# Both edges of the expert stage of a mixture-of-experts kernel: order of gathers and stores, place of the h loads, first shared chunk in halves

### What does this kernel compute?

```python
w = weight[adapter_ids]; h = jnp.einsum('bsi,boi->bso', x, w)        # 8 batches of 256 tokens
gu_s = h @ shared_w_gate_up.T                                        # shared expert, 2 x 1024 wide
shared_out = jax.nn.silu(g_s) * u_s @ shared_w_down.T
probs = softmax(h @ gate_w.T); topk = 2 of 16 experts, values renormalized
gu = jnp.einsum('th,eih->eti', h, w_gate_up)                         # routed experts, 2 x 256 wide
act = jax.nn.silu(g) * u
out_e = jnp.einsum('eti,ehi->eth', act, w_down)
out = x + sum over the two experts of (weight * out_e) + shared_out
```

### What does the change do?

At the entry, the gather of tile 3 goes ahead of the stores of `rows_q3` 2 and 3, and the loop of gathers is shifted by one tile. The four loads of h go from ScalarE's queue near the end of the stage to the sync engine's queue, one block after each of the expert loads 3 to 6. VectorE turns h in two tile steps, not one. In the last step the first shared chunk is split in halves, the first half ahead of the activation's parts on both engines and the second half after them; TensorE waits for the first half only (`post_begun`) and for the second at k = 4. The gate product of the second feature block goes ahead of the wait for the eviction of the last tile.

```diff
-            with sp.Fori(0, FILL) as f:
+            for f in range(2):
+                loads_and_fill(f)
+            for m in range(QM):
+                sp.wait_ge(rows_out[m], 16)
+            sp.wait_ge(gu_mm, 3)
+            for j in range(BLOCKS):
+                loads_and_fill(2 + j)
+                load_hT(sp, 0, (j,))
+            with sp.Fori(2 + BLOCKS, FILL) as f:
                 loads_and_fill(f)
...
             gather_h(2, 0, 1)
+            gather_h(3, 1, 1)
             store_rows(rows_q3, acc_dram, 0, 0, (2, 3))
...
-                with pool.If(run > i):
-                    gather_h(2 * i + 3, 1, i + 1)
+                with pool.If(but2 + 1 > i):
                     gather_h(2 * i + 4, 0, i + 2)
+                    gather_h(2 * i + 5, 1, i + 2)
+            gather_h(2 * but2 + 6, 0, but2 + 3)
...
-                pe.wait_ge(w_split, c + 3)
+                if between:
+                    pe.wait_ge(post_begun, 1)
+                else:
+                    pe.wait_ge(w_split, c + 3)
                 for k in range(KT):
                     if k == 3 and between:
                         between()
+                    if k == KT // 2 and between:
+                        pe.wait_ge(w_split, c + 3)
...
+            shared_half(0, POST, 0, 1)
             pe.wait_ge(y_ev, 4 * run + 8)
             pe.sem_inc(passed, 1)
-            shared_chunk(0, 0, 0, begun=True)
+            shared_half(1, POST, 0, 0)
+            shared_half(1, POST, 0, 1)
...
# ScalarE, tile_step
-                if not last:
-                    act.wait_ge(gu_mm, s + 2)
+                act.wait_ge(gu_mm, s + 2)
+                if last:
+                    act.wait_ge(raw_in[0], 16 * (POST // 2 + 1))
+                    copy(w_split_sb[:, 0, 0, 0:CH // 2], raw[0][:, 0:CH // 2]).then_inc(w_hi, 1)
+                else:
                     tile_hi(s + 1, 1 - par, tile_hT[1 - par])
                 act_hi(s - 1, 1 - par)
...
                 if last:
-                    act.wait_ge(gu_mm, s + 2)
-                    act.wait_ge(raw_in[0], 16 * (POST // 2 + 1))
-                    for hf in range(2):
-                        copy(w_split_sb[:, 0, 0, hf * CH // 2:(hf + 1) * CH // 2], raw[0][:, hf * CH // 2:(hf + 1) * CH // 2]).then_inc(w_hi, 1)
+                    copy(w_split_sb[:, 0, 0, CH // 2:CH], raw[0][:, CH // 2:CH]).then_inc(w_hi, 1)
...
-            for m in range(QM):
-                act.wait_ge(rows_out[m], 16)
-            load_hT(act, 0)
...
# VectorE, tile_step
-                if not last:
+                if last:
+                    w_lo_half(POST, 0, 0, begun=post_begun)
+                else:
                     tile_lo(s + 1, 1 - par, tile_hT[1 - par])
                 act_lo(s - 1, 1 - par)
...
-                if last:
-                    w_lo_half(POST, 0, 0)
-                    w_lo_half(POST, 0, 1)
...
                 if not last:
                     with dve.If(new == 1):
                         expert_gu_lo(2 * CH - odd * (2 * CH), 4 * e1, (2, 3))
+                else:
+                    w_lo_half(POST, 0, 1)
...
-            tile_step(2 * but2 + 3, 1, but2 + 3)
-            tile_step(2 * but2 + 4, 0, but2 + 4, turn_hT=True)
+            tile_step(2 * but2 + 3, 1, but2 + 3, turn_hT=(0, 1))
+            tile_step(2 * but2 + 4, 0, but2 + 4, turn_hT=(2, 3))
```

More of the change, by code:

```diff
@@ L181, in adaln_ffn_kernel @@
         w_split = sem("w_split")
+        post_begun = sem("post_begun")
         x_in = sem("x_in")
@@ L271, in adaln_ffn_kernel, with load_hT @@
         h_quarters = h_dram.rearrange("(q i t) (j c) -> q j t i c", q=QUARTERS, t=32, j=BLOCKS)
-        def load_hT(engine, qq):
-            for j in range(BLOCKS):
+        def load_hT(engine, qq, blocks=range(BLOCKS)):
+            for j in blocks:
                 engine.dma_start(q_blk[32 * j:32 * (j + 1), :, :],
@@ L603, in shared_half, with shared_gate_up @@
                 last.then_inc(su_mm if half else sg_mm, 1)
-            def shared_gate_up(v0, c, par, after=None, fbs=(0, 1), begun=False):
+            def shared_gate_up(v0, c, par, after=None, fbs=(0, 1)):
                 for fb in fbs:
                     pe.wait_ge(s_mul, v0 + fb + 1)
-                    if not (begun and fb == 0):
-                        shared_half(0, c, par, fb)
+                    shared_half(0, c, par, fb)
                     shared_half(1, c, par, fb)
@@ L747, in _, with shared_chunk @@
             down_tile(2 * run + 2, 0, EXPERTS, (EXPERTS - 1) % 2)
+            shared_half(0, POST, 0, 1)
             pe.wait_ge(y_ev, 4 * run + 8)
             pe.sem_inc(passed, 1)
-            def shared_chunk(qq, jj, par, begun=False):
-                shared_gate_up(FB * qq + FB + 4 * jj + 2 * par, POST + SH_CHUNKS * qq + 2 * jj + par, par, begun=begun)
-            shared_chunk(0, 0, 0, begun=True)
+            shared_half(1, POST, 0, 0)
+            shared_half(1, POST, 0, 1)
+            def shared_chunk(qq, jj, par):
+                shared_gate_up(FB * qq + FB + 4 * jj + 2 * par, POST + SH_CHUNKS * qq + 2 * jj + par, par)
             shared_chunk(0, 0, 1)
@@ L1054, in lo, with w_lo_half @@
                 return nc.vector.tensor_tensor(dst, src, hi.bitcast(F32), ALU.subtract)
-            def w_lo_half(c, slot, hf):
+            def w_lo_half(c, slot, hf, begun=None):
                 dve.wait_ge(w_hi, 2 * c + hf + 1)
@@ L1061, in w_lo_half @@
                     ins.then_inc(w_split, 1)
+                elif begun is not None:
+                    ins.then_inc(begun, 1)
             def x_lo_part(b, slot):
@@ L1366, in hT_turn_parts, with tile_step @@
                                         q_blk[:, :, 64 * i:64 * (i + 1)].rearrange("p i (k c) -> p i k c", c=32)).then_inc(hT_turned, 1)
-            def tile_step(s, par, count, last=False, split_hT=False, turn_hT=False):
+            def tile_step(s, par, count, last=False, split_hT=False, turn_hT=()):
                 (new_before, e1_before, odd_before), (new, e1, odd) = load_meta(mybir.EngineType.DVE, s - 1, 2)
-                if not last:
+                if last:
+                    w_lo_half(POST, 0, 0, begun=post_begun)
+                else:
                     tile_lo(s + 1, 1 - par, tile_hT[1 - par])
@@ L1374, in tile_step @@
                     expert_d_lo(2 * WD - odd_before * (2 * WD), 2 * e1_before)
-                if last:
-                    w_lo_half(POST, 0, 0)
-                    w_lo_half(POST, 0, 1)
-                else:
+                if not last:
                     with dve.If(new == 1):
                         expert_gu_lo(2 * CH - odd * (2 * CH), 4 * e1, (0, 1))
-                if turn_hT:
-                    hT_turn_parts(16, (0, 1))
                 mul_tile(s, par)
@@ L1386, in tile_step @@
                 if turn_hT:
-                    hT_turn_parts(16, (2, 3))
+                    hT_turn_parts(16, turn_hT)
                 if split_hT:
```

### What does the profiler show before the change?

One profiled execution on the slowest core, in us unless ns is written; L12 is line 12 of the kernel. 1 busy time (PEld: TensorE's weight loads), 2 busy tenths in 40 slices (PEclk: granted clock), 3 DMA queues, 4 the chain that ended last, 5 costly groups with the idle time before them and its releaser, 6 DMA issues.

```text
span 1085.9 us, 16090 instructions
## 1 busy us (share of the span) xinstructions
PE 1071.3 (99%) x4938; PEld 882.9 (81%) x4939; DVE 618.5 (57%) x650; ACT 475.9 (44%) x569; POOL 282.0 (26%) x325
## 2 busy tenths in 40 slices
PE   8999999999999999999999998999999999999998
PEld 7888888888888788888888886788888888888887
DVE  6656555435775668776865856344562445534454
ACT  6755565542312557766655744423222322222310
POOL 1000000000015666566655560131003110032040
PEclk9999999999999999999999999999999999999999
DMA  9766665632256667887887878474366535663355
GB/s 352 298 244 252 232 245 192 234 121 78 78 194 219 251 242 271 313 315 293 326 356 260 295 238 254 179 277 165 65 238 243 190 116 127 237 236 135 116 178 208
DMA packets 46388, 240.65 MB, mean 222 GB/s; under 512 B 6354, under 2 KB 12626, under 8 KB 36434
## 3 DMA queue, kind: packets, MB, share of 16 engines
q1 hardware_dynamic: 18322, 152.05, 38.5%
q0 software_dynamic: 19008, 62.41, 16.6%
q10 hardware_dynamic: 9024, 25.76, 6.6%
HBM read 200.87 MB, written 43.52 MB: 225 GB/s over the span
## 4 chain that ended last, share of the span: by engine, by line
PE 93%; DMA 3%; DVE 1%; issue 1%; ACT 0%; SPq 0%; POOL 0%; ACTq 0%; POOLq 0%; DVEq 0%
PE bank L515 30%; PE bank L517 30%; PE bank L516 30%; DMA q_blk<-h_dram 2%; PE bank L536 1%; PE bank L528 1%; DMA h_in<-h_dram,idx_h 1%; PE bank L718 1%; DMA raw<-cond_w 1%; DVE w_split_sb L1054 0%; SPq L303 0%; ACT w_split_sb L787 0%; DVE tile_f L1336 0%; DVE q_f L1365 0%; POOL h_in L456 0%
## 5 line engine op out<-in xcount | busy, mean ns | idle before, releaser
L1054 DVE TENSOR_TENSOR w_split_sb<-raw,w_split_sb 128x2048 fp32r<-128x2048 f32 (+3 forms) x152 | 258.6, 1723 | 87.8 <-ACT w_split_sb L787 87.5
L787 ACT ACTIVATE w_split_sb<-raw 128x2048 fp32r<-128x2048 f32 (+3 forms) x152 | 218.2, 1461 | 71.8 <-PE bank L517 53.8
L456 POOL DMA_INDIRECT h_in<-h_dram,idx_h x156 | 181.5, 1163 | 121.2 <-DVE tile_f L1336 79.0
L515 PE MATMUL bank<-hT_hi,w_split_sb 128*128 128x512 f32 x512 | 199.9, 390 | 2.0 <-DVE e_act L1354 1.1
L517 PE MATMUL bank<-hT_hi,w_split_sb 128*128 128x512 f32 x512 | 199.2, 389 | 0.0
L516 PE MATMUL bank<-hT_lo,w_split_sb 128*128 128x512 f32 x512 | 199.2, 389 | 0.0
L515 PE MATMUL bank<-w_split_sb,tile_hT 128*128 (+1 forms) x312 | 125.1, 401 | 0.8 <-issue 0.8
L517 PE MATMUL bank<-w_split_sb,tile_hT 128*128 (+1 forms) x312 | 122.0, 391 | 0.0
L516 PE MATMUL bank<-w_split_sb,tile_hT 128*128 (+1 forms) x312 | 121.9, 391 | 0.0
L515 PEld LDWEIGHTS bank<-hT_hi,w_split_sb 128*128 128x128 f32 x512 | 96.1, 188 | 22.7 <-DVE w_split_sb L1054 1.5
L517 PEld LDWEIGHTS bank<-hT_hi,w_split_sb 128*128 128x128 f32 x512 | 96.1, 188 | 20.0
(11 more groups left out here) (152 smaller groups left out, 1470.3 us busy)
## 6 DMA issues: line engine op xcount, KB each, us to landing
raw<-sh_gu_w SPq DMA_DIRECT2D x16, 2048.0 KB, 9.4
raw<-exp_gu_w SPq DMA_DIRECT2D x16, 2048.0 KB, 9.2
raw<-cond_w SPq DMA_DIRECT2D x14, 2048.0 KB, 8.5
y_dram<-y_out ACTq DMA_DIRECT2D x39, 512.0 KB, 3.5
raw<-sh_down_w SPq DMA_DIRECT2D x8, 2048.0 KB, 7.7
raw<-exp_down_w SPq DMA_DIRECT2D x16, 1024.0 KB, 9.0
h_dram<-h_blk POOLq DMA_DIRECT2D x16, 512.0 KB, 6.3
x_raw_sb<-xT SPq DMA_DIRECT2D x7, 1024.0 KB, 9.9
```

Of the source, the lines that this page charges most:

```text
L456: nc.gpsimd.indirect_dma_start(out=h_in[par][:, i, :], out_offset=None, in_=h_blocks, in_offset=bass.IndirectOffsetOnAxis(ap=idx_h[par][:, ...
L515: nc.tensor.matmul(dst, lhs[0], rhs[0], start=first, stop=False)
L787: return nc.scalar.activation(dst, src, ACT.Copy)
L1054: return nc.vector.tensor_tensor(dst, src, hi.bitcast(F32), ALU.subtract)
```

### What were the times without the change?

| | |
|---|---|
| median of 3 runs | 1088.24 us (1087.21 to 1088.31) |
| profiled execution | 1087.48 us, span 1085.9 us, mean granted clock 0.998 |
| TensorE busy | 1071.3 us (99%) |
| VectorE, ScalarE, GpSimd busy | 618.5, 475.9, 282.0 us |
| TensorE waits, 340 to 380 us | 1.5 us, on e_aT |
| stretch 380 to 640 us | TensorE busy 260.00 of 260.00 us, DMA share 0.80 |
| TensorE waits, 638 to 656 us | 2.3 us, on e_aT |
| TensorE waits, 655 to 705 us | 1.1 on e_act, 0.9 on y_out, 0.8 issue, 0.7 on e_aT |
| last piece of the gather of tile 3 | issued at 360.53, landed 8.42 us later |

### What did the forecast say?

TensorE was taken as the bound; gains of 1.5 + 2.0 + 1.6 + 0.7 + 1.1 + 0.9 = 7.8 us, less 0.5 allowed, gave 1088.2 - 7.3 = 1080.9 us, range 1077.8 to 1084.4.

### Faster or slower?

The edit saved 0.6% of the run time.

The changed kernel takes 1080.93 us (median of 6 runs, 1080.64 to 1081.62) beside 1087.24 us for the kernel before (6 runs, 1086.16 to 1088.31) on the same chip: 6.3 us less, ratio 0.994, 95% interval 0.993 to 0.995. The span fell from 1085.9 to 1079.5 us.

What follows compares the result with a forecast made beforehand.

Steps and rivals of the forecast that it cites:

- TensorE is the bound, and all gain is at the edges of the expert stage: Whole kernel: TensorE busy 1071.3 of 1085.9 us, never waiting from 380 to 640 us, so only edge losses can be won.
- The wait of 1.5 us at the entry goes: Near 372 us: gather 3 ahead of the stores brings the tile some 5 us sooner, winning 1.5 us.
- at most 0.3 us of the wait of 2.3 us stays: Near 653 us, TensorE's e_aT wait: moving the loads of h to the sync engine wins 2.0 us.
- 1.6 us for the fall of the granted clock behind that wait: After the wait near 653 us: clock at 0.72 and 0.50 for two 2 us stretches; without the wait, no fall.
- The issue gap stays at 0.8 us: After the wait near 653 us: a TensorE gap of 0.8 us, counted as staying, so nothing won.
- The three waits at the exit go: Stage exit: earlier turns, split first chunk and earlier gate product take 0.7, 1.1 and 0.9 us.
- new small gaps: Allowance of 0.5 us lost to these and to the four 512 KB loads added between expert loads.
- The way to the other side: Expert stage: four loads of h each delay a tile 2 us and drop the clock, about 1094.8 us; slower's chance 0.05.

### Why the range held, and where the sum was off

**The main cause.** TensorE set the time of this kernel, and it lost it in a few waits at the entry and exit of the expert stage. The largest came from ScalarE: it issued the four loads of h just ahead of an eviction, which took 1.98 us of its time. The high parts that ScalarE makes behind that eviction came late, so did the low parts that VectorE makes from them, and TensorE waited 2.31 us for the low part of an activation. When the sync engine issued the same loads at the same moment in the kernel before, the wait was 0.30 us and the time 1083.74 us in place of 1087.62. When ScalarE was given four or eight loads of only 2 KB in the changed kernel, the wait came back as 2.91 and 5.71 us and the time rose from 1080.9 to 1085.1 and 1089.0 us. So it was ScalarE's issue time, not the data in flight. With all of the change, which also sets the gathers at the entry and the splits and products at the exit in another order, the kernel takes 1080.93 us in place of 1087.24. The Trainium skill, "Trainium Kernel Development and Optimization", section "Key Constraints", says that DMAs from the sync, scalar and GpSimd queues share the same 16 DMA engines and that spreading them "only saves the sequencer's issue time". The traces agree on the saving (a wait of 0.30 us in place of 2.31 with the sync engine issuing), and here it is the largest part of the gain.

**TensorE is the bound, and all gain is at the edges of the expert stage: right.** From 380 to 638 us it was busy 258.00 of 258.00 us before and after, and all 6.5 us by which the changed trace is ahead came in between 352 and 787 us.

**The wait of 1.5 us at the entry goes, because the gather of tile 3 comes some 5 us sooner: right in kind.** With the gather of tile 3 ahead of the two stores alone, the wait was gone and the time was 1.15 us shorter (1086.47 beside 1087.62, interval 0.1 to 2.2 us). The gather came less early than forecast; in the trace of the whole change its last piece was issued at 358.01 and not 360.53 us, and its turn started at 365.77 and not 368.97 us. That sufficed.

**With the four loads off ScalarE, at most 0.3 us of the wait of 2.3 us stays: right.** It was 0.2 us after the change and 0.30 us with only the issuing engine changed.

**1.6 us for the fall of the granted clock behind that wait: over-sized.** The prediction took the 0.72 and 0.50 of two stretches in one profiled execution as a loss of every execution, all of it on the end. Of 24 later executions of the kernel before, 12 had a mean granted clock of 0.998 and 12 one of 1.000, with medians of 1087.8 and 1086.9 us; of 19 more it was 11 and 8, with 1087.5 and 1086.6 us. So the clock fell in about half of them, and those were 0.9 us longer, with much overlap. The mean clock does not tell where it fell: the traced execution of the kernel with only the exit changed had its falls near 10 and 376 us, and none behind its wait of 2.50 us near 657 us.

Why 0.9 and not 1.6 us is argued and not shown: the waits that follow the fall are shorter. Behind the fall in the kernel before the next two were 0.78 and 0.71 us; in the kernel with only the exit changed, with the clock at 1.00, they were 1.38 and 1.19 us. A slower TensorE would come later to things it would have waited for. No trace of the kernel before without a fall was kept. With 1.38 and 1.19 us put in its place, the waits that the change saves add up to 5.8 us, and the medians of the executions at 1.000 differ by 6.0 us (1086.9 and 1080.9), which fits.

Elsewhere the price was another. By medians, with only the loads of h moved, three executions at 0.998 took 1085.7 us and four at 0.999 or 1.000 took 1083.6, 2.1 us apart, though the wait near 650 us was 0.30 us in that kernel's trace. No trace shows where the clock fell in those three; behind the wait near 373 us, 1.6 us in that trace, is one place where it may have. With only the gathers moved, six at 0.998 took 1086.2 us and two at 1.000 took 1086.8, so no price shows. In the changed kernel, where behind the first 11 us no gap is over 1.41 us, none of six executions had a mean clock under 1.000. With four small loads added to ScalarE, and a wait of 2.91 us in the trace, 7 of 10 had; with eight, and 5.71 us, all 10 had. So in this kernel a longer wait came with a fall more often.

**The issue gap stays at 0.8 us: wrong.** The prediction took the gap of TensorE near 667 us, for which the profile shows no releaser, as it stood. It was 1.41 us after the change, 1.26 to 1.59 us in five other traces and 0.97 us with eight small loads on ScalarE. It stands where TensorE's program leaves its loop over pairs of tiles. The 0.78 us of before was the odd one. The gap was 1.38 to 1.59 us in the four traces without a fall of the clock near 655 us and 0.78 to 1.31 us in the four with one, so a slow clock ahead may let the sequencer catch up, but no run tested that.

**The three waits at the exit go, 0.7 us behind the turns of h, 1.1 us on e_act and 0.9 us on y_out: right, with 1.0 us to pay back.** All three went. In their place stand 0.41 us on e_aT at 677.70 us, where the first low half of the shared weights goes ahead of the activation's low part on VectorE, and 0.55 us at 706.00 us, where TensorE now comes to the second shared chunk before it is split. With only the shared chunk in halves and the products in the new order, the time fell by 1.4 us (1086.21 beside 1087.62) of the forecast 2.0. The 0.5 us that the prediction allowed "for new small gaps" was half of what they took, before the larger issue gap is counted.

**The way to the other side, in which the four loads of h among the expert loads delay tiles and the time rises to 1094.8 us: did not happen.** The four loads among the experts raised the DMA share from 0.80 to 0.85 and made no wait.

**The sum.** 7.3 us were forecast and 6.3 measured beside the same runs; the time came out at the predicted 1080.9 us because the runs of the kernel before had a median of 1087.24 us this time, 1.0 us below the 1088.24 us of three runs that the sum started from. That the point was hit is luck; the gain was 1.0 us too high. In the profiled pair, which had the clock's fall before, it closes as 1.5 + 2.1 + 1.7 (2 x 0.28 + 2 x 0.50 + 2 x 0.08 us, the last for 658 to 660 us) + 0.7 + 1.1 + 0.9 = 8.0 us won, less 0.6 + 0.4 + 0.55 = 1.6 us: 6.4 us, the difference of the spans.

**The parts.** Alone, the loads of h, the gather of tile 3 and the order at the exit gave 3.7, 1.15 and 1.4 us by their medians, 6.3 in sum, as much as the whole. By the ratios it is 0.26%, 0.1% and 0.1% beside 0.6%, with intervals of about 0.1% on each, so a part that only the whole change brings, the clock that no longer falls anywhere, is not excluded.

### What carries over to other kernels?

A DMA costs the engine that issues it time before it moves a byte, 0.5 us each for these loads of 1 KB pieces. Where that engine also evicts or splits for the bounding engine, issue from one that has nothing else to do; doing it hundreds of microseconds earlier brought no more than that. And when one profile shows a dip of the clock, look at the clock of all executions before it is priced, and ask which later waits it hides.

### What did the runs show of the hardware?

- The granted clock falls behind some waits of TensorE and not behind others of the same size: it fell to 0.50 to 0.52, half speed, the 1.2 GHz level, after waits of 2.31, 2.49, 2.91 and 5.71 us near 650 us, and after one of 1.8 us near 374 us, but not after one of 2.50 us near 657 us, nor after one of 2.71 us that ended at 10.8 us in the changed kernel. The Trainium skill, "TensorE: Matmul & The Clock Gate", section "Part 1: The HAM clock gate", says that the gate follows how busy the engine has been of late and passes all pulses or half of them; the half level and its place behind waits agree.
- Issue times on ScalarE: 0.36 to 0.51 us for a load of one block of h, 0.34 to 0.39 us for a 512 KB store of y, 0.60 to 0.62 us (0.82 once) for a 2 KB row from DRAM to DRAM.
- ScalarE and TensorE each show a gap where their programs leave the loop over tiles, in most traces with no releaser: 1.4 us on ScalarE where it issues no loads there, and 0.78 to 1.59 us on TensorE in the eight traces. No part of the change removed it.
